# Attention score matmuls on 48 to 50 rows: two heads in the two halves of the partitions, issued in pairs

### What is the reference?

```python
xn = layernorm(x) * (1 + scale_a) + shift_a            # scale and shift from t_emb @ wt_attn
q, k, v = heads(xn @ wq + bq), heads(xn @ wk + bk), heads(xn @ wv + bv)
attn = softmax(q @ k.T / sqrt(16))                     # per batch and head, 512 x 512
x = x + concat_heads(attn @ v) @ wo + bo
xn = layernorm(x) * (1 + scale_f) + shift_f
x = x + gelu(xn @ w1 + b1) @ w2 + b2
```

### What was edited?

Each head's stack has three parts of 16 rows (high by high, high by low, low by high; the product of the low parts goes) and, for the shifted tiles, two rows for the maximum. One head of a pair lies in partitions 0 to 49, the other in partitions 64 to 113, so a matmul reads 48 or 50 rows in one half. TensorE issues two score matmuls, one in each half, at every even tile, and two shifted ones at every odd tile. The stacks are loaded by twelve DMAs of 64 KB a unit in place of eight of 128 KB, and the tiles' order follows the pairs. The columns of wq and wk are permuted to match. The constant rows are set by one memset of k_stack, which the first loads wait for.

```diff
-    K_A = 4 * HD + 1
+    K_A = 3 * HD
     K_B = K_A + 2
+    HALF, PAIRS = P // 2, 2
...
-        q_stack = sb("q_stack", [P, UB, G, S], F32R)
-        k_stack = sb("k_stack", [P, UB, G, S], F32R)
+        q_stack = sb("q_stack", [P, UB, PAIRS, S], F32R)
+        k_stack = sb("k_stack", [P, UB, PAIRS, S], F32R)
...
+        def score_tile(t):
+            e, pair, qt = 1 - t % 2, t // 2 // T, t // 2 % T
+            return e, pair, qt, TILES // 2 * e + T * pair + qt
+
+        def prob_tile(t):
+            kt, e, pair = t // G, t % 2, t % G // 2
+            return kt, e, pair, PAIRS * e + pair
...
-                for stack, parts, count in ((q_stack, (qh, qh, q_lo, q_lo), split[0]),
-                                            (k_stack, (kh, k_lo, kh, k_lo), split[1])):
+                for stack, parts, count in ((q_stack, (qh, qh, q_lo), split[0]),
+                                            (k_stack, (kh, k_lo, kh), split[1])):
                     wait(sp, qk_lo_ok, count)
                     for n, part in enumerate(parts):
-                        sp.dma_start(stack[HD * n:HD * n + HD, slot, :, :].bitcast(F32),
-                                     part[rows, :]).then_inc(stack_in[slot % 2], 16)
+                        for e in range(2):
+                            row, head = HALF * e + HD * n, HALF * (slot % 2) + PAIRS * HD * e
+                            sp.dma_start(stack[row:row + HD, slot, :, :].bitcast(F32),
+                                         part[head:head + PAIRS * HD, :]).then_inc(stack_in[slot % 2], 16)
...
+            def score_matmul(i, g, t, s):
...
+                n = TILES * g + t
+                wait(pe, max_ok, TILES * UB * i + n + 1 - bank_age(n))
+                e, pair, qt, _ = score_tile(t)
+                rows = slice(HALF * e, HALF * e + K_A)
+                pe.matmul(scores[bank_of(n)][:, :], q_stack[rows, g, pair, P * qt:P * qt + P],
+                          k_stack[rows, g, pair, :], start=True, stop=True).then_inc(scores_ok, 1)
+
+            def shifted_matmul(i, g, t, u):
...
+                wait(pe, exp_ok, TILES * u - (t == 0) if first else TILES * u + t + 1 - len(ring))
+                kt, e, pair, _ = prob_tile(t)
+                rows = slice(HALF * e, HALF * e + K_B)
+                pe.matmul(ring[t % len(ring)][:, :], k_stack[rows, slot, pair, P * kt:P * kt + P],
+                          q_stack[rows, slot, pair, :], start=True, stop=True).then_inc(shifted_ok, 1)
...
                     for t in range(TILES):
-                        if live(s, UNITS):
...
+                        for pair in (t - t % 2, t - t % 2 + 1):
+                            if t % 2 == 0 and live(s, UNITS):
+                                score_matmul(i, g, pair, s)
+                            if t % 2 == 1 and live(s - LAG, UNITS):
+                                shifted_matmul(i, g, pair, s - LAG)
```

More of the change, by code:

```diff
@@ L117, in cond_transformer_block @@
         h_full = probs[:, 0, :, :]
-        h_hi = q_stack[:, 0, :, :]
-        h_lo = q_stack[:, 1, :, :]
-        ym = [(xm_hi[:, :, :], xm_lo[:, :, :]), (k_stack[:, 0, 0:C, :], k_stack[:, 1, 0:C, :])]
+        h_hi = q_stack[:, 0:2, :, :].rearrange("p a b s -> p (a b) s")
+        h_lo = q_stack[:, 2:4, :, :].rearrange("p a b s -> p (a b) s")
+        ym = [(xm_hi[:, :, :], xm_lo[:, :, :]), (k_stack[:, 0, :, :], k_stack[:, 1, :, :])]
         VB, MOD = FT * B, FT * B + C * B
@@ L229, in by_head_in_unit @@
         def by_head_in_unit(ap):
-            return ap.rearrange("p (u h d) -> p u d h", u=2, h=G)
+            return ap.rearrange("p (u h d) -> p u d h", u=4, h=PAIRS)
         def in_order(ap):
-            return ap.rearrange("p (u d h) -> p u d h", u=2, h=G)
+            return ap.rearrange("p (u d h) -> p u d h", u=4, h=PAIRS)
+        def score_tile(t):
[4 more added lines that the diff above has]
+            return kt, e, pair, PAIRS * e + pair
         block = ctx.enter_context(nc.Block())
@@ L276, in load_stacks @@
                 wait(sp, shifted_ok, freed)
-                rows = slice(64 * (slot % 2), 64 * (slot % 2) + 64)
                 qh, kh = q_hi[:, :].bitcast(F32), k_hi[:, :].bitcast(F32)
-                for stack, parts, count in ((q_stack, (qh, qh, q_lo, q_lo), split[0]),
-                                            (k_stack, (kh, k_lo, kh, k_lo), split[1])):
+                for stack, parts, count in ((q_stack, (qh, qh, q_lo), split[0]),
+                                            (k_stack, (kh, k_lo, kh), split[1])):
                     wait(sp, qk_lo_ok, count)
                     for n, part in enumerate(parts):
-                        sp.dma_start(stack[HD * n:HD * n + HD, slot, :, :].bitcast(F32),
-                                     part[rows, :]).then_inc(stack_in[slot % 2], 16)
+                        for e in range(2):
+                            row, head = HALF * e + HD * n, HALF * (slot % 2) + PAIRS * HD * e
+                            sp.dma_start(stack[row:row + HD, slot, :, :].bitcast(F32),
+                                         part[head:head + PAIRS * HD, :]).then_inc(stack_in[slot % 2], 16)
             def load_max(u, slot):
@@ L288, in load_max @@
                 for n, part in enumerate((m_hi, m_lo)):
-                    sp.dma_start(q_stack[K_A + n:K_A + n + 1, slot, :, :].bitcast(F32),
+                    sp.dma_start(q_stack[K_A + n:P:HALF, slot, :, :].bitcast(F32),
                                  part[:, :].bitcast(F32)).then_inc(max_in[slot % 2], 16)
+            sp.wait_ge(consts_ok, 1)
             load_stacks(0, 0, 0, 0)
@@ L345, in add_b2 @@
                 add_bias(b, b2_bc[:, None, :].to_broadcast([P, T, D]), resid2_ok)
-            pool.memset(k_stack[64:64 + K_B - K_A + 1, :, :, :].bitcast(F32), 1.0).then_inc(consts_ok, 1)
-            pool.wait_ge(consts_ok, 1)
+            pool.memset(k_stack[:, :, :, :].bitcast(F32), 1.0).then_inc(consts_ok, 1)
             inverse_root(0, stats_ok, var_eps_ok, rstd_ok)
-            pool.wait_ge(rstd_ok, 1)
-            pool.memset(q_stack[64:65, :, :, :].bitcast(F32), 0.0).then_inc(consts_ok, 1)
-            pool.wait_ge(consts_ok, 2)
             split_qk(0, 0)
@@ L418, in take_qk @@
                 u = UB * b + 2 * (n // 2)
-                done = 128 * (u // 2) if isinstance(u, int) else 256 * b + 128 * (n // 2)
+                done = 192 * (u // 2) if isinstance(u, int) else 384 * b + 192 * (n // 2)
                 wait(act, stack_in[0], done)
@@ L450, in batch @@
                     for t in range(TILES):
-                        kt, h = t // G, t % G
+                        kt, _, _, h = prob_tile(t)
                         if live(s - LAG, UNITS):
@@ L454, in batch @@
                             wait(act, shifted_ok, TILES * u + t + 1)
-                            if h == 0:
+                            if t % G == 0:
                                 wait(act, pv_ok, T * u + kt - 1)
@@ L716, in batch @@
                                 wait(dve, max_turned, s - 1)
-                            dve.tensor_reduce(neg_max[:, g % 2, t:t + 1], scores[bank_of(TILES * g + t)][:, :], AX.X, ALU.max,
+                            col = score_tile(t)[3]
+                            dve.tensor_reduce(neg_max[:, g % 2, col:col + 1], scores[bank_of(TILES * g + t)][:, :], AX.X, ALU.max,
                                               negate=True).then_inc(max_ok, 1)
@@ L888, in sum_values @@
                 last.then_inc(pv_ok, 1)
+            def score_matmul(i, g, t, s):
+                if t == 0:
+                    wait(pe, stack_in[g % 2], 192 * (s // 2 + 1) if isinstance(s, int)
+                         else 384 * i + 192 * (g // 2 + 1))
+                n = TILES * g + t
[5 more added lines that the diff above has]
+            def shifted_matmul(i, g, t, u):
+                slot = (g + LAG) % UB
+                if t == 0:
+                    wait(pe, max_in[slot % 2], 32 * (u // 2 + 1) if isinstance(u, int)
+                         else 64 * i + 32 * (g // 2))
+                ring = shifted_ring(i)
+                if t == 0 and not live(i, B):
+                    wait(pe, max_ok, TILES * UNITS)
+                first = isinstance(i, int) and i == B and g == 0 and t < len(ring)
+                wait(pe, exp_ok, TILES * u - (t == 0) if first else TILES * u + t + 1 - len(ring))
[3 more added lines that the diff above has]
+                          q_stack[rows, slot, pair, :], start=True, stop=True).then_inc(shifted_ok, 1)
             def batch(i):
@@ L1049, in _ @@
             pe.wait_ge(qk_ok, 2)
-            pe.wait_ge(consts_ok, 2)
+            pe.wait_ge(consts_ok, 1)
             def turn_y(j, c, bank):
```

### Where does the old version spend its time?

One profiled execution on the slowest core, in us unless ns is written; L12 is line 12 of the kernel. 1 busy time (PEld: TensorE's weight loads), 2 busy tenths in 40 slices (PEclk: granted clock), 3 DMA queues, 4 the chain that ended last, 5 costly groups with the idle time before them and its releaser, 6 DMA issues.

```text
span 792.5 us, 14081 instructions
## 1 busy us (share of the span) xinstructions
PE 757.6 (96%) x4320; PEld 517.5 (65%) x4320; DVE 517.4 (65%) x965; ACT 471.4 (59%) x862; POOL 224.8 (28%) x188
## 2 busy tenths in 40 slices
PE   6889999999999999999999999999999999999997
PEld 6776546556565555656555565564538899999997
DVE  6278778687778868768877786858823544544610
ACT  2313767766666766766667677666685454454443
POOL 7441112103103110310311121021005555656653
PEclk7778999999999999999999999999999999999999
DMA  9464644554334554334554334554000000000001
GB/s 319 72 85 71 161 55 70 71 75 56 54 54 67 76 70 57 54 54 72 70 73 54 54 54 72 74 70 56 2 2 2 0 28 27 26 26 26 0 27 54
DMA packets 28088, 47.32 MB, mean 60 GB/s; under 512 B 5495, under 2 KB 8861, under 8 KB 28061
## 3 DMA queue, kind: packets, MB, share of 16 engines
q1 hardware_dynamic: 25820, 41.20, 34.1%
q10 hardware_dynamic: 2240, 5.77, 1.9%
HBM read 8.67 MB, written 4.19 MB: 16 GB/s over the span
## 4 chain that ended last, share of the span: by engine, by line
PE 72%; DMA 11%; SPq 7%; ACT 3%; DVE 2%; issue 2%; POOL 1%; ACTq 0%; DVEq 0%; POOLq 0%
PE scores L901 13%; PE shifted L914 12%; PE pv L886 11%; PE scores L813 11%; DMA k_stack<-k_lo 11%; PE work L813 9%; SPq L283 7%; PE shifted L1069 6%; PE pv L1069 3%; PE scores L1069 3%; ACT q_lo L424 1%; ACT probs L461 1%; PE turn L875 1%; DVE xhat L573 1%; PE work L853 1%
## 5 line engine op out<-in xcount | busy, mean ns | idle before, releaser
L717 DVE TENSOR_REDUCE neg_max<-scores 128x1 f32<-128x512 f32 x512 | 334.3, 682 | 125.9 <-PE scores L901 124.7
L461 ACT ACTIVATE probs<-shifted 128x512 f32<-128x512 f32 x496 | 275.5, 599 | 96.5 <-PE shifted L914 90.8
L901 PE MATMUL scores<-k_stack,q_stack 65*128 65x512 f32 x512 | 222.8, 438 | 6.8 <-DMA k_stack<-k_lo 4.1
L914 PE MATMUL shifted<-q_stack,k_stack 67*128 67x512 f32 x496 | 203.1, 411 | 12.7 <-ACT probs L461 12.1
L901 PEld LDWEIGHTS scores<-k_stack,q_stack 65*128 65x128 f32 x512 | 98.0, 193 | 120.5 <-DVE neg_max L717 95.3
L886 PE MATMUL pv<-probs,v_ones 128*32 128x512 f32 x1024 | 136.4, 605 | 0.8 <-ACT probs L461 0.7
L914 PEld LDWEIGHTS shifted<-q_stack,k_stack 67*128 67x128 f32 x496 | 93.9, 189 | 51.0 <-ACT probs L461 40.7
L393 POOL TENSOR_TENSOR q_stack<-probs,q_stack 128x512 fp32r<-128x512 f32 x64 | 82.9, 1299 | 100.1 <-ACT probs L537 95.0
L534 ACT ACTIVATE q_stack<-scores,b_now 128x512 fp32r<-128x512 f32 x64 | 44.1, 690 | 86.9 <-PE scores L813 86.8
L573 DVE TENSOR_SCALAR xhat<-resid,mean_var,rstd 128x256 f32 (+1 forms) x64 | 69.1, 1113 | 24.3 <-POOL rstd L315 24.3
L326 POOL TENSOR_TENSOR q_lo<-q_lo,q_hi 128x512 f32<-128x512 f32 x16 | 20.4, 1276 | 124.3 <-ACT q_lo L424 124.3
(11 more groups left out here) (170 smaller groups left out, 1158.2 us busy)
## 6 DMA issues: line engine op xcount, KB each, us to landing
q_stack<-q_hi SPq DMA_DIRECT2D x64, 128.0 KB, 3.8
q_stack<-q_lo SPq DMA_DIRECT2D x64, 128.0 KB, 4.6
k_stack<-k_hi SPq DMA_DIRECT2D x64, 128.0 KB, 5.2
k_stack<-k_lo SPq DMA_DIRECT2D x64, 128.0 KB, 5.5
out_dram<-resid ACTq DMA_DIRECT2D x8, 512.0 KB, 2.6
probs<-in_L_cond_w_dram SPq DMA_DIRECT2D x2, 1024.0 KB, 9.4
resid<-in_x_dram SPq DMA_DIRECT2D x1, 2048.0 KB, 9.3
resid<-in_x_dram SPq DMA_DIRECT2D x1, 1536.0 KB, 13.9
```

Of the source, the lines that this page charges most:

```text
L461: act.activation(probs[:, kt % 2, h, :], ring[t % len(ring)][:, :], ACT.Exp, scale=float(HD) ** -0.5).then_inc(exp_ok, 1)
L717: dve.tensor_reduce(neg_max[:, g % 2, t:t + 1], scores[bank_of(TILES * g + t)][:, :], AX.X, ALU.max, negate=True).then_inc(max_ok, 1)
L901: pe.matmul(scores[bank_of(n)][:, :], q_stack[0:K_A, g, h, P * qt:P * qt + P], k_stack[0:K_A, g, h, :], start=True, stop=True).then_inc(sc ...
L914: pe.matmul(ring[t % len(ring)][:, :], k_stack[0:K_B, slot, h, P * kt:P * kt + P], q_stack[0:K_B, slot, h, :], start=True, stop=True).then ...
```

### What were the times without the change?

| what | before |
|---|---|
| median of three runs | 797.72 us |
| lowest and highest run | 794.8 and 798.13 us |
| span of the profiled execution (no other time of it is listed) | 792.5 us |
| TensorE matmul busy | 757.6 us (96%) |
| TensorE weight loads busy | 517.5 us (65%) |
| VectorE busy | 517.4 us (65%) |
| ScalarE busy | 471.4 us (59%) |
| GpSimd busy | 224.8 us (28%) |

### What was predicted before the run?

TensorE, busy 56.10 of 57 us, was taken to bound the attention. Per two units, 7.7 us saved less 2.7 and 2.3 left 2.7, counted as 1.5 for VectorE; 16 x 1.5 = 24 us gave 774 us, range 748 to 802.

### Did it help?

Slower: a run takes 5.4% more time than it did.

The changed kernel takes 848.06 us (median of four executions, 835.42 to 863.54); the kernel before takes 797.61 us (794.8 to 798.13). The ratio is 1.0544, with a 95% interval of 1.0475 to 1.0612: clearly slower. The ratio is of two executions (835.42 and 845.09 us), since the other two (851.03 and 863.54) are longer at a lower clock; the profile shown is of the one of 851.03 us, with a span of 849.2 us.

The account below looks back on a forecast made before the run.

Parts of the forecast that it names:

- Two matmuls in separate halves overlap: Attention, score and shifted matmuls on TensorE: each pair costs 0.24 us instead of 0.48, saving 7.7 us for two units.
- The price of layout changes: Attention, around twelve projections a batch: a layout change and one back, 0.2 to 0.45 us each, up to 2.7 us for two units.
- the sum: Attention, two units: 7.7 us saved, less 2.7 and 2.3, leaves 2.7, of which 1.5 counted; 24 us over 16 such pairs.
- the engine that sets the pace: Attention: TensorE, busy 56.10 of 57 us, against VectorE's 46.70 and ScalarE's 39.97.
- The stack loads: ScalarE's q_hi overwrite every second unit: still waits for the loads as TensorE arrives earlier, so 2.3 us is given back.
- the last landing: Stack loads: twelve issues of 0.59 us replace eight with a quarter less data, so the last arrival stays about where it is.
- the 2.3: Every two units: TensorE arrives some 2.3 us earlier at ScalarE's wait for the stack loads, and that gain is given back.
- what the prediction took off for VectorE: Attention, two units: VectorE is busy 82% with three score banks, so 1.5 us of the remaining 2.7 us was counted.
- The way to the other side: Attention: paired matmuls or weight loads serialise, layout changes cost 43 us, about 840 us; slower by over 0.5% had chance 0.18.

### Why was the prediction wrong?

**The main cause.** The change is slower because of the order in which TensorE issues its matmuls. With TensorE's old order and all else of the change kept, the kernel took 768.74 us instead of 848.06; with the new order alone in the kernel before, it took 844.02 instead of 797.38. At a granted clock of 1.00, a round of four units (one batch) takes 67.8 us before, 71.3 with the change, 71.4 with the new order alone and 62.8 with the old order and the new stacks. The order does two things together. The shifted pair comes behind the projection, the sums or the turns of the even tile, so during the block ScalarE has no tile to take the exponential of. And ScalarE's program copies the block's result between the two exponentials of a pair, so the pair's second bank comes free only after the block, the copy and the exponential; with two shifted banks, TensorE must wait for that before the next pair. TensorE, ScalarE and TensorE follow each other in a ring at each block: ScalarE's idle time before the exponentials rose from 96.5 to 221.1 us. With the shifted pairs put ahead of the block but the copies unmoved the kernel took 870.41 us, with the copies put behind both exponentials but the pairs unmoved 833.34, with both moved 775.59. More banks for the shifted tiles were not tried.

**Two matmuls in separate halves overlap: right.** The prediction counted 0.24 us for a pair in place of 0.48. The chain of waits of the kernel after shows it, with the layout change beside it (L823 is a projection, L923 shifted, L908 scores):

```profile
160.87 1.62 PE work L823 x12
162.49 0.43 PE shifted L923 x2
162.91 0.24 PE scores L908 x2
```

Two score matmuls take 0.24 us together, and elsewhere two of their weight loads 0.19 us, as long as one. The Trainium skill says in "TensorEngine Tiling (Array Packing)", section "Key Properties", that different tiles of the array can load weights and multiply in parallel; the trace agrees (0.24 us for two matmuls, 0.19 for two loads).

**The price of layout changes: right, and payable.** The prediction's estimate was 0.2 to 0.45 us for a change of array layout and back, at each block between the scores. A block of twelve matmuls in the chain of the kernel before:

```profile
301.42 1.43 PE work L813 x12
```

It took 1.43 us there and 1.62 us after, and the pair behind it 0.43 instead of 0.24: 0.19 + 0.19 = 0.38 us, or an estimated 36 us if all twelve blocks in each of eight batches pay as much (the prediction calls them projections; eight are, and four are turns). The same section of the Trainium skill, "Key Properties" of "TensorEngine Tiling (Array Packing)", says that a change of tiling mode drains the engine; these 0.19 us agree with it. The kernel with the old order and the new stacks pays the price too and is 29 us faster than before.

**Where the sum failed: the order counted for nothing.** The prediction took TensorE as the engine that sets the pace (56.10 of 57 us busy), and from there counted matmul time saved as time gained, with the stack loads and VectorE as the only other limits. It read the change's steps (two score matmuls in one, two shifted ones in the next) as the same work in pairs, and never followed a tile through the banks in the new order. The saving was not turned into time: with the new order a round at full clock takes 71.4 us with the old matmuls and 71.3 with the overlapping ones. TensorE's idle time rose from 792.5 - 757.6 = 34.9 to 849.2 - 777.4 = 71.8 us, and where the second shifted matmul of a pair waits for its bank (at one block it starts at 303.12 us, the first at 301.89), the two no longer overlap.

For the old order that same sum, 774 us, would have been near the 768.74 measured, but in part by luck. At full clock that kernel gains 67.8 - 62.8 = 5.0 us a round, where the sum counted 3.0 (1.5 for two units); and its mean clock was 0.951 instead of 0.978, which the sum left out.

**The stack loads: not as counted.** The prediction had the last landing stay about where it was, and 2.3 us for every two units given back to ScalarE's wait for it. It shows no working for the 2.3. A DMA of 64 KB lands 2.3 us after its issue (median of the q_hi loads; 2.2 for the others), where those of 128 KB took 3.8 to 5.5 (medians of the four parts). In the changed kernel no refill of q_hi waits for a load at all. With the old order the wait is there, but smaller: 18.4 us in 12 waits, 1.5 us each, where it was 33.6 in 13, 2.6 each, before. ScalarE's idle time before the refill (us, times), first before, then with the old order and the new stacks:

```profile
  DMA k_stack<-k_lo: 33.6, 13
```

```profile
  DMA k_stack<-k_hi: 18.4, 12
```

The chain of waits still passes through the twelve loads there, so what they cost that kernel is open, as is what the prediction took off for VectorE.

**The way to the other side: the time met by chance, the cause wrong.** The prediction named 840 us if the pairs or their weight loads serialised. They don't; the 848 us have another cause.

**The clock made it worse, and is not the main cause.** The mean granted clock was 0.978 in the profile before and 0.925 in the one after, with stretches of 6 us at 0.50, the 1.2 GHz level. The changed kernel's own executions go from 835.42 us at 0.954 to 863.54 at 0.909, 6.2 us for each 0.01; carried on to 0.978 as an estimate, that is 835.42 - 2.4 x 6.2 = 820 us, so roughly half of the 50 us would remain at the clock of before. The rounds at full clock say much the same: 3.5 us more in each of eight batches, 28 us. And at nearly the same clock, the new stacks took 835.42 us with the new order (0.954) and 769.75 with the old one (0.951). What lowers the clock is not shown. The executions of the old order with half-array matmuls had 0.935 to 0.959, those of the new order with the old matmuls 0.924 to 0.963, and those of the kernel before beside them 0.966 to 0.974, so neither the waits nor the half arrays account for it alone.

### What carries over to other kernels?

When matmuls are regrouped, follow one tile through its bank on all engines: who fills it, who empties it, and what each engine's program has between the two. A group as large as its ring of banks leaves no slack, so the consumers must take the whole group without another wait between, and the group belongs ahead of a long block, so that they have work while the block runs. An engine busy 96% of the span sets the pace only in the order that it has; its saved time is worth something only if the others still find their work in time.

### What did the hardware show that was not expected?

The clock can stay low under a TensorE that counts as fully busy. In the kernel with the new stacks and TensorE's old order, the clock was at 0.50 for most of 40 to 88 us. Its last 6 us, and then the same stretch of the kernel before (length, then busy us and instructions of TensorE's matmuls and weight loads, VectorE, ScalarE and GpSimd; granted clock, DMA share, GB/s):

```profile
82.00:88.00 6.00, 6.00 (x20) 2.80 (x20) 2.79 (x6) 2.17 (x4) 0.00 (x0) 0.50 0.43 138
```

```profile
82.00:88.00 6.00, 6.00 (x34) 3.58 (x27) 3.28 (x6) 4.52 (x10) 2.56 (x2) 1.00 0.65 259
```

Both show TensorE busy 6.00 of 6 us, with 20 matmuls at the low level and 34 at the high one. What held the clock down there was not tried.

Small stack loads were cheaper than the prediction thought: twelve DMAs of 64 KB, issued every 0.63 us, land 2.3 us after issue, so the last data are there some 11 x 0.63 + 2.3 = 9.2 us after the first issue. With eight of 128 KB at the same pace the last one takes 5.87 us, and the data are there 7 x 0.65 + 5.87 = 10.4 us after the first issue.
